# Context of eight heads in one block a slot later, with two buffers for the first heads' transposes

### What does this kernel compute?

```python
def reference(x, adj, L0_gnn_W, Wq, bq, Wk, bk, Wv, bv, Wo, bo):
    h = relu(layernorm(x))
    deg = sum(adj, -1)
    agg = adj @ h / maximum(deg, 1e-6)
    x = x + relu(concat([h, agg]) @ L0_gnn_W.T)
    h = relu(layernorm(x))
    q, k, v = (h @ W.T + b for each of Wq, Wk, Wv)          # 8 heads of 32
    scores = q @ k.T * 32 ** -0.5 * (adj + adj)
    ctx = softmax(scores, -1) @ v
    return x + ctx @ Wo.T + bo
```

### What was edited?

TensorE's program: the two halves of the context of batch i-1 (slots 2 and 4) become one block in slot 5, ahead of that slot's transposes. The v product goes from slot 1 to slot 2, and the self product from slot 5 ahead of the transposes to slot 6 behind them. ScalarE: the copy of the context goes from slot 4 to 6, that of v from slot 4 ahead of the exponentials to slot 5 behind them, and that of self, still in slot 6, goes behind the exponentials. VectorE: the context's remainder goes from slot 5 to 7. `attn_t` of 8 heads becomes two buffers for heads 0 to 3, by parity of the batch, and one for heads 4 to 7; the semaphore of the first half is gone.

```diff
-        attn_t = sb("attn_t", [P, H, T, N])
+        attn_t_first = [sb(f"attn_t_first{p}", [P, G, T, N]) for p in range(2)]
+        attn_t_last = sb("attn_t_last", [P, G, T, N])
...
-            def context(i, ft):
-
-                for c in range(T):
-                    for j in range(G):
-                        h = G * ft + j
-                        last = mm(ps_ctx[D * j:D * j + D, ft, :], v_sb[i[1] % 2][:, c, D * h:D * h + D],
-                                  attn_t[:, h, c, :], start=(c == 0), stop=(c == T - 1))
+            def context(i):
+
+                for ft, attn_t in enumerate((attn_t_first[i[1] % 2], attn_t_last)):
+                    for c in range(T):
+                        for j in range(G):
+                            h = G * ft + j
+                            last = mm(ps_ctx[D * j:D * j + D, ft, :], v_sb[i[1] % 2][:, c, D * h:D * h + D],
+                                      attn_t[:, j, c, :], start=(c == 0), stop=(c == T - 1))
                 return last
...
-                    if g == 4 and there(i, -1):
+                    if g == 5 and there(i, -1):
                         m = shifted(i, -1)
 
                         wait_count(pe, s_attn_copied, m, H, H)
-                        context(m, 1).then_inc(s_ctx, 1)
-                    if g == 5 and there(i, 3):
...
-                        product(ps_front[0], h1t, W, first_m=W0).then_inc(s_self, 1)
+                        wait_count(pe, s_v_copied, m, 1, 1)
+                        wait_count(pe, s_ctx_lo, m, 1, 0)
+                        if at_start(m, 0):
+                            pe.wait_ge(s_bias_copied, 1)
+                        context(m).then_inc(s_ctx, 1)
...
-                    if g == 1 and there(i, 1):
+                    if g == 2 and there(i, 1):
...
                         product(ps_front[0], h2t, W, first_m=WV).then_inc(s_v, 1)
-                    if g == 2 and there(i, -1):
...
-                        context(m, 0).then_inc(s_ctx_half, 1)
...
+                    if g == 6 and there(i, 3):
+                        m = shifted(i, 3)
...
+                        wait_count(pe, s_h1t_lo, m, 1, 1)
+                        bank_read(pe, (s_v_copied, shifted(m, -2)),
+                                      (s_added, shifted(m, -5)),
+                                      (s_self_copied, shifted(m, -1)))
+                        product(ps_front[0], h1t, W, first_m=W0).then_inc(s_self, 1)
...
-                wait_count(act, s_ctx if g % H >= G else s_ctx_half, used, 1, 0)
-                nc.scalar.activation(attn_t[:, g % H, :, :], ps_t[g % 2][:, :, :], copy)\
+                if g % H < G:
+                    wait_count(act, s_ctx, used, 1, -1)
+                    held = attn_t_first[used[1] % 2]
+                else:
+                    wait_count(act, s_ctx, used, 1, 0)
+                    held = attn_t_last
+                nc.scalar.activation(held[:, g % G, :, :], ps_t[g % 2][:, :, :], copy)\
                   .then_inc(s_attn_copied, 1)
...
-                    if g == 4 and there(i, -1):
+                    if g == 6 and there(i, -1):
                         m = shifted(i, -1)
 
                         wait_count(act, s_ctx, m, 1, 1)
                         wait_count(act, s_out, m, 1, 0)
                         nc.scalar.activation(ctxt[0][:, :, :], ps_ctx[:, :, :], copy).then_inc(s_ctx_hi, 1)
-                    if g == 4 and there(i, 1):
-                        m = shifted(i, 1)
...
+                    if g == 5 and there(i, 1):
+                        m = shifted(i, 1)
+
+                        wait_count(act, s_v, m, 1, 1)
+                        wait_count(act, s_ctx, m, 1, -1)
+                        nc.scalar.activation(v_sb[m[1] % 2][:, :, :], ps_front[0][:, :, :], copy)\
+                          .then_inc(s_v_copied, 1)
```

More of the change, by code:

```diff
@@ L169, in build @@
         s_attn_copied = sem("s_attn_copied")
-        s_ctx_half, s_ctx = sem("s_ctx_half"), sem("s_ctx")
+        s_ctx = sem("s_ctx")
         s_ctx_hi, s_ctx_lo = sem("s_ctx_hi"), sem("s_ctx_lo")
@@ L402, in iteration @@
                             warm(WARM_SECOND)
-                    if g == 4 and there(i, -1):
+                    if g == 5 and there(i, -1):
                         m = shifted(i, -1)
                         wait_count(pe, s_attn_copied, m, H, H)
-                        context(m, 1).then_inc(s_ctx, 1)
-                    if g == 5 and there(i, 3):
-                        m = shifted(i, 3)
+                        wait_count(pe, s_v_copied, m, 1, 1)
+                        wait_count(pe, s_ctx_lo, m, 1, 0)
                         if at_start(m, 0):
[L412 to L417, removed]
-                        product(ps_front[0], h1t, W, first_m=W0).then_inc(s_self, 1)
+                            pe.wait_ge(s_bias_copied, 1)
+                        context(m).then_inc(s_ctx, 1)
                     if g == 7 and there(i, 2):
@@ L482, in iteration @@
                         transposed(ps_front[2], y2).then_inc(s_y2t, 1)
+                    if g == 6 and there(i, 3):
+                        m = shifted(i, 3)
+                        if at_start(m, 0):
+                            pe.wait_ge(s_w_hi, 2)
+                            pe.wait_ge(s_w_lo, 2)
+                        wait_count(pe, s_h1t_lo, m, 1, 1)
[3 more added lines that the diff above has]
+                        product(ps_front[0], h1t, W, first_m=W0).then_inc(s_self, 1)
             run(pe, iteration)
@@ L577, in iteration @@
                           .then_inc(s_h2t_hi, 1)
+                    if g == 5 and there(i, 1):
[4 more added lines that the diff above has]
+                          .then_inc(s_v_copied, 1)
+                    if g == 6 and there(i, 3):
+                        m = shifted(i, 3)
+                        wait_count(act, s_self, m, 1, 1)
+                        wait_count(act, s_l0_sum, m, 1, 0)
+                        nc.scalar.activation(self_part[:, :, :], ps_front[0][:, :, :], copy)\
+                          .then_inc(s_self_copied, 1)
+                        if at_start(m, 0):
+                            act.wait_ge(s_w_vo, 16 * 3)
+                            rounded_weights(WV, WO + T)
                     if g == 6 and there(i, 2):
@@ L729, in iteration @@
                                                ALU.max, ALU.subtract).then_inc(s_h2t_lo, 1)
[L730 to L735, removed]
                     if g == 5 and there(i, 3):
@@ L756, in iteration @@
                         v.reciprocal(deg_inv[:, :], deg_max[:, :]).then_inc(s_deg_inv, 1)
+                    if g == 7 and there(i, -1):
+                        m = shifted(i, -1)
+                        wait_count(dve, s_ctx_hi, m, 1, 1)
+                        v.tensor_tensor(ctxt[1][:, :, :], ps_ctx[:, :, :], f32(ctxt[0][:, :, :]), ALU.subtract)\
+                         .then_inc(s_ctx_lo, 1)
                     if g == 7 and there(i, 2):
```

### What does the profiler show before the change?

The page is one execution under the profiler, slowest core; times in us unless marked ns, Lnnn a source line. Parts: engine busy times, 40 slices in busy tenths (PEclk is TensorE's granted clock), DMA queues, the critical chain, the costliest instruction groups (busy, mean ns, idle before and its releaser), DMA issues.

```text
span 631.7 us, 21377 instructions
## 1 busy us (share of the span) xinstructions
PE 610.1 (97%) x5554; PEld 557.7 (88%) x5554; DVE 544.8 (86%) x2149; ACT 542.0 (86%) x1606; POOL 462.7 (73%) x1000
## 2 busy tenths in 40 slices
PE   8779999999999999999999999999999999999975
PEld 7779999999999999999999999999999999999764
DVE  5788998898989989898999899998989989898763
ACT  3349988988998988998898899889889989888995
POOL 3347788877778777777887777788777787876672
PEclk9998999999999999999999999999999999999999
DMA  5275555655555555565575556557556565664520
GB/s 183 84 194 151 153 165 153 167 158 139 156 161 159 161 161 138 143 171 159 144 180 157 132 143 170 162 149 174 149 139 153 160 162 159 180 152 98 138 78 35
DMA packets 50997, 94.30 MB, mean 149 GB/s; under 512 B 9233, under 2 KB 9234, under 8 KB 50962
## 3 DMA queue, kind: packets, MB, share of 16 engines
q1 hardware_dynamic: 50962, 93.89, 55.6%
HBM read 26.74 MB, written 8.39 MB: 56 GB/s over the span
## 4 chain that ended last, share of the span: by engine, by line
PE 90%; DVE 3%; ACT 3%; issue 2%; POOL 1%; DMA 1%; POOLq 0%; SPq 0%; ACTq 0%; DVEq 0%
PE ps_front L314 48%; PE ps_t L323 17%; PE ps_ctx L362 10%; PE ps_s L341 10%; PE ps_front L323 4%; ACT probs L504 2%; DMA w_raw<-w 1%; POOL probs L802 0%; DVE masked L632 0%; POOL rstd L827 0%; ACT attn_t L514 0%; DVE l_sum L670 0%; DVE stats L603 0%; DVE w_lo L614 0%; DVE out_sb L660 0%
## 5 line engine op out<-in xcount | busy, mean ns | idle before, releaser
L802 POOL TENSOR_SCALAR probs<-probs,inv_sum 128x256 f32<-128x256 f32 x512 | 257.2, 514 | 93.1 <-DVE inv_sum L642 91.8
L504 ACT ACTIVATE probs<-masked,neg_max 128x256 f32<-128x256 f32 x512 | 256.6, 508 | 43.6 <-POOL neg_max L793 43.5
L632 DVE CUSTOM_DVE_ANT_0 masked<-ps_s,mask 128x256 f32<-128x256 f32 x512 | 194.2, 417 | 34.6 <-PE ps_s L341 22.2
L323 PE MATMUL ps_t<-ident,probs 128*128 128x128 f32 x1024 | 156.1, 275 | 7.0 <-ACT attn_t L514 5.3
L514 ACT ACTIVATE attn_t<-ps_t 128x512 f32<-128x512 f32 x256 | 151.1, 591 | 0.6 <-PE ps_t L323 0.5
L323 PEld LDWEIGHTS ps_t<-ident,probs 128*128 128x128 f32 x1024 | 116.7, 140 | 21.9 <-issue 16.5
L341 PE MATMUL ps_s<-kq_stack 96*128 96x256 f32 x512 | 119.0, 314 | 0.0
L504 ACT ACTIVATION_READ_ACCUMULATOR probs<-masked,neg_max 128x1 f32 x512 | 100.8, 197 | 0.0
L341 PEld LDWEIGHTS ps_s<-kq_stack 96*128 96x128 f32 x512 | 77.7, 190 | 12.9 <-DVE row_max L632 12.3
L314 PE MATMUL ps_front<-w_hi,h1t_hi 128*128 128x256 f32 x256 | 75.1, 294 | 1.0 <-DVE h1t_lo L647 0.9
L314 PE MATMUL ps_front<-h2t_hi,w_hi 128*128 128x256 f32 x256 | 72.0, 281 | 1.6 <-DVE h2t_lo L728 1.6
(11 more groups left out here) (75 smaller groups left out, 1511.1 us busy)
## 6 DMA issues: line engine op xcount, KB each, us to landing
kq_stack<-kq SPq DMA_DIRECT2D x384, 128.0 KB, 2.7
x_sb<-x SPq DMA_DIRECT2D x32, 256.0 KB, 2.7
adjt_sb<-adjt SPq DMA_DIRECT2D x32, 256.0 KB, 4.4
adjq_sb<-adjq SPq DMA_DIRECT2D x32, 256.0 KB, 2.8
mask<-adjq_sb SPq DMA_DIRECT2D x32, 256.0 KB, 2.3
out<-out_sb SPq DMA_DIRECT2D x32, 256.0 KB, 2.8
w_raw<-w SPq DMA_DIRECT2D x2, 256.0 KB, 4.2
w_raw<-wq SPq DMA_DIRECT2D x1, 256.0 KB, 4.9
```

The source lines that it names most:

```text
L323: last = nc.tensor.transpose(dst[:, f, t * P:t * P + P], src[:, t, f * P:f * P + P], ident[:, :])
L504: last = nc.scalar.activation(probs[p][:, t, :], masked[p][:, t, :], ACT.Exp, bias=neg_max[:, p, t:t + 1], scale=SCALE2, accum_out=row_sum ...
L632: last = v.tensor_tensor_reduce(out=masked[p][:, t, :], in0=ps_s[g % 2][:, t, :], in1=mask[m][:, t, :], scale=1.0, scalar=LOWEST, op0=ALU. ...
L802: last = gp.tensor_scalar(probs[p][:, t, :], probs[p][:, t, :], inv_sum[:, p, t:t + 1], 0.0, ALU.mult, ALU.add)
```

### How long did it take before?

| what | value |
|---|---|
| time, median of 3 | 633.18 us |
| profiled execution, own time | 633.6 us |
| its span | 631.7 us |
| TensorE (PE) busy | 610.1 us, 97% |
| VectorE (DVE) busy | 544.8 us, 86% |
| ScalarE (ACT) busy | 542.0 us, 86% |
| GpSimd (POOL) busy | 462.7 us, 73% |
| granted TensorE clock, mean | 0.997 of full speed |

### What happened to the run time?

Slower: a run takes 7.7% more time than it did.

The changed kernel takes 682.68 us (median of 4 runs, 681.34 to 683.34), against 633.2 us before (median of 4): ratio 1.0774, 95% interval 1.0751 to 1.0796. It is slower, and the time lies far outside the range that was given.

A forecast was written before the change was run, and what follows sets the result against it. TensorE, busy for 97% of the span, was taken as the bound. 633.2 us less 8.5 for joins, plus 3 for new waits and 1 at the end, gave 628.7; predicted 629 us, range 622 to 636.

The forecast's parts named there:

- What bounds the kernel: Whole kernel: TensorE bounds it, busy for 97% of the span, an iteration taking about 18.5 us.
- The joins: TensorE around the context: one entry and one exit fewer saves 0.25 to 0.3 us an iteration, 8 to 9 us over 32.
- The waits: New TensorE waits, from the late v copy and short slots 1 to 3: 0.1 us an iteration, 3 us.
- The strongest way to slower: Short slots: ScalarE and GpSimd lag, TensorE waits 0.4 us an iteration for attn_t and v_sb copies, about 637 us; slower 0.23.
- The end of the kernel: Last batch: its whole context stands behind its last copy, about 1 us more.
- the drain of a half: Each context half on TensorE: part of its 1.00 us is drain that one block of 32 has only once, estimated 0.15 us.

### Why was the prediction wrong?

**What happened.** The change was forecast to take 633 us to 629 us and took it to 682.7 us. The main cause is the new place of ScalarE's copy of v, together with that of the self product. The copy now stands behind the exponentials of slot 5, where it had stood ahead of those of slot 4, and the self product, which needs the PSUM bank that this copy empties, stands behind slot 5's transposes as well. The kernel before with only the v and self work moved in this way, and the context left in two halves, took 684.2 us: that is the whole loss without any move of the context. The same with the v copy back in its old place took 650.5 us. So 33.7 us of it is the place of one copy of 0.6 us in ScalarE's order, and 17 us the new places of the products and of the copy of self. In the change itself the two causes overlap: there the v copy put ahead of the exponentials of slot 5 gave back 15.2 us (667.5 us), and other waits then set the time.

**What bounds the kernel: right before, wrong after.** TensorE did run without a gap (no matmul waited in 200 us of the steady part), and so the time was taken as TensorE's work plus small waits. After the change a loop over all four engines sets the iteration: output and neighbour product, additions and layer norm on VectorE and GpSimd, attention scaling and row maximum on GpSimd, then on ScalarE the exponentials of slot 4, nbr_in_hi, h2t_hi, an attn_t copy, the exponentials of slot 5 and the v copy, then the self product, q and k, and the next output product. ScalarE was busy for only 79% and TensorE for 91%, but the loop has no slack. The v copy stood 10.3 us behind the output product's start before and 14.0 us after. The self product started 14.7 us behind it, and 5.2 us of TensorE's work follow: 19.9 us. With the context in its two old places and the late v copy, the self product started 14.95 us behind, so the loop is hardly touched by where the context stands.

**The joins: right, a little high.** The prediction's saving: one entry and one exit of the context fewer was put at 0.25 to 0.3 us an iteration, 8 to 9 us in all. The iteration less its three waits measured 18.35 us against 18.57: 0.22 us, about 7 us over 32 iterations. The whole context holds TensorE for 1.86 us in place of 2.00.

**The waits: the step that failed.** The prediction had a term for new waits of TensorE. The right object was named in it (the copy of v behind exponentials, ahead of the self product, with 1.1 us of work between context and self product), but the waits were put at 0.1 us an iteration, 3 us. They measured 1.59 us an iteration, about 50 us: 0.61 for scaled probabilities ahead of slot 4's transposes, 0.53 for y2 (the second layer norm's result) ahead of its transposes, 0.45 for the copy of v ahead of the self product. The prediction did see that the slots ahead of slot 4 become short, but looked there for a wait for attn_t copies; the waits for the probabilities and for y2 it did not name. The strongest way to slower that was named, 0.4 us of waiting for attn_t and v copies and 637 us, was of the right kind and four times too small. The size came from comparing the copy's own 0.59 us with the 1.1 us at hand. What had to be compared was the place of the whole queue: v is copied behind the exponentials of slot 4, nbr_in_hi, h2t_hi, the attn_t copy and the exponentials of slot 5, and those of slot 4 start only when GpSimd's neg_max of that head comes. The rows of the kernel before held this (GpSimd's timeline for the first, ScalarE's for the others):

```profile
308.47 0.19 POOL L793 TENSOR_SCALAR neg_max<-row_max 128x2 f32<-128x2 f32 x1
```

```profile
308.69 0.51 ACT L504 ACTIVATE probs<-masked,neg_max 128x256 f32<-128x256 f32 x1
...
309.70 0.58 ACT L566 ACTIVATE nbr_in_hi<-ps_front 128x512 fp32r<-128x512 f32 x1
...
311.13 0.52 ACT L504 ACTIVATE probs<-masked,neg_max 128x256 f32<-128x256 f32 x1
...
312.21 0.60 ACT L514 ACTIVATE attn_t<-ps_t 128x512 f32<-128x512 f32 x1
```

The output product of this iteration started at 297.85. A v copy behind the exponentials of slot 5 would stand at 312.21, 14.4 us behind it. With 0.6 us for the copy and the 5.2 us of TensorE's work from self product to output product, an estimate from these rows is an iteration of 20.2 us, where 19.94 was measured. In none of these kernels does neg_max come much earlier or later: it started 10.6 us behind the output product before and 10.3 to 10.4 us behind it in the change, with the context block in slot 4, with the context in its old halves and with the earlier v copy. By its rows GpSimd works up to it from 304.91 in the change, with pauses of about 0.1 us.

The Trainium skill, "Perfetto Trace Analysis", section "Tensor Engine Instruction (MATMUL, LD_WEIGHTS)", says that ScalarE, VectorE and GpSimd work strictly in order. The traces here agree: with the context block moved up to slot 4 in the changed kernel, ScalarE stood idle for 0.45 us for the nbr_in product while the v copy waited behind it, and that kernel took 693.6 us.

**The context's move: its price was not seen.** The prediction counted the context's 2 us of work as equal wherever they stand. They had covered a latency. Before, 9.7 us lay between the output product's start and slot 4's transposes of probabilities (297.85 to 307.56), and these never waited; after, TensorE gets there sooner, and the transposes started at 308.25 behind 300.20, 8.05 us, 0.61 of them waiting. With the v copy put ahead of slot 5's exponentials and the context block left in slot 5 the kernel took 667.5 us, and the waits for the probabilities and for y2 were the only ones left of the three. So the context's new place is a second cause. Its size isn't shown alone. With the products' new places and the v copy in its old one, but the context in its two old halves, the kernel took 650.5 us, 17 us less; but between these two also lie the block form, the two buffers, the later copies of the context and one slot of the v copy. With only the block and the v copy brought to slot 4 it took 662.1 us, 5.4 us less, and waited 0.5 us ahead of the block for the last attn_t copy instead. The second cause does not add to the first: with the late v copy, all moves together (682.7 us) cost no more than the v and self work alone (684.2 us). In the change TensorE's waits in slot 4 fall into the time for which it would otherwise have waited at the self product, which starts 14.7 to 15.0 us behind the output product in both.

**The end of the kernel: right that it is small.** About 1 us was put on the last batch's context. Behind the last output nothing was lost (0.1 us); 5.4 us were lost ahead of the first output, which the prediction left out, and their cause was not traced.

**What stays open.** The v product's own move from slot 1 to 2 was never undone alone; the 17 us hold it, the self product's and that of the self copy. In the one trace that has only these (650.5 us) a single wait of 0.56 us, at slot 6's transposes, accounts for the whole longer iteration (19.11 us against 18.57), and the self product is what had stood between these transposes and those before. The block form against two halves, and the two buffers, were not tried in the old slots. In the kernel with the block and the v copy in slot 4 and the self product in slot 5, 654.5 us, the two waits that are left, 0.5 us ahead of the block for the last attn_t copy and 0.34 to 0.44 us ahead of the output product for ctxt_lo, are more than the 0.6 us by which its iteration is longer than before, so no further cost of the block form or the v product's slot shows there.

### What carries over to other kernels?

When an engine runs without a gap, each group of its work is also the time in which another engine finishes something; before a group is moved, list which results are awaited next on either side of its old place, and measure how early they arrive. For a copy that empties a shared bank, compare its place in its engine's queue, with all that stands ahead of it and what that waits for, with the moment at which the next user comes; the copy's own length doesn't tell. And test the parts of such a change one by one: here one part alone cost as much as all, and one copy put ahead of one head's exponentials gave back a third.

### What was not expected of the hardware?

- A wait of TensorE costs more than the matmul's row shows. In the change the self product's wait was given as 0.24 us and its group started 0.45 us late; with the v and self work moved alone 0.83 us was given where 1.06 us were lost. The weight load ahead of it stops as well (in the second of these kernels the loads of these groups stood idle for 11.5 us in 11 iterations, the matmuls for 9.2).
- One of three repeated gaps showed a bank still held. The Trainium skill, "Perfetto Trace Analysis", section "Optimization Strategy", says that the same gap repeating on the engine that should be saturated can mean too few buffers in SBUF or PSUM. The trace agrees for bank 0: 10 waits for v_sb in 200 us, 0.24 us each and all at the self product; here the order on ScalarE was enough to remove them. The two others, as regular (0.5 and 0.4 us), were waits for data, the probabilities and y2.
- A block of 32 context matmuls took 1.86 us where two blocks of 16 took 1.00 us each: the second half of the block followed the first by 0.88 us (311.49 to 312.37). So a half holds TensorE for 0.12 us more when other work follows than when its like does. The prediction took this for the drain of a half, at 0.15 us; that it is the drain was not shown.
